# Gated delta rule layer with experts: the last two merge products issued in pairs, the gram products in two parts

## Chip, cores and metric

One core of one Trainium2 chip. The metric is the time of one execution on the device in microseconds (us), the median of several runs. TensorE (PE) multiplies, VectorE (DVE), ScalarE (ACT) and GpSimd (POOL) work on elements, SyncE (SP) issues the DMAs. PE reads from SBUF and writes to PSUM, which has eight banks.

## The reference, cut to what matters

The layer is a gated delta rule attention followed by a mixture of experts, both between layer norms, on 2 sequences of 512 tokens with 256 channels. The attention has 16 key heads with two value heads each, all of 128 channels. Inside a chunk the rule needs the inverse of a unit lower triangular matrix:

```python
M = -jnp.tril(jnp.einsum('bhnik,bhnjk->bhnij', k_beta, k) * decay, k=-1)
T = solve_triangular(eye - M, jnp.broadcast_to(eye, M.shape), lower=True)
v_new = jnp.einsum('bhnij,bhnjd->bhnid', T, v_beta)
attn = jnp.where(lower_incl, jnp.einsum('bhik,bhjk->bhij', q_i, k_i) * dm_i, 0.0)
```

The kernel uses chunks of 128 tokens, so a head has 8 units (2 sequences of 4 chunks) and, with two value heads, 16 matrices of 128 x 128, all float32.

## The kernel before

Everything lies in one function, `build`, with one program for each engine, written out by hand. The engines are tied by semaphores alone; within an engine the order of the program is the order of issue. The loop over the 16 key heads (`body(n, ...)` in each program) works on two or three heads at once: the merges, the recurrence and the output of head n, the projections, convolution, transposes and gram products of head n + 1, and the first projections of head n + 2. `more` says that there is a head n + 1 (so for n = 0 to 14), `most` that there is a head n + 2.

PSUM is split into two rings of four banks. Ring B holds the merge products of head n and all that follows in that head, ring A what belongs to the projections of other heads. A job j of ring B uses bank j % 4; PE counts each filled job in `filled_b`, the engine that empties it counts in `drained_b[j % 4]`. `free_b` waits until the job before in the same bank is drained, `drained_from_b(n, j)` until job j itself is.

**The merges.** The inverse of each matrix is built from inverted 16 x 16 blocks on the diagonal in three doublings. `merge_step` (L613) issues one step for one group g of four matrices: steps 0 to 2 join blocks of 16, steps 3 to 5 blocks of 32, steps 6 and 7 blocks of 64. In steps 6 and 7 only products of 64 x 64 by 64 x 64 are left. Step 6 (L635) reads partitions 0 to 63 and writes partitions 64 to 127, and ACT copies the result to `Xm` (L955). Step 7 (L639) reads that copy on partitions 64 to 127 and writes partitions 0 to 63, and ACT copies the result into `U2`, the finished inverse. A matrix product in float32 appears as two records in the trace, so a step of 16 matrices has 32 records, a group of four has 8.

**The order on PE** (`body`, L776). The eight steps are issued one after another, each for its four groups. Behind step 5 comes `back` (L679): transposes of the normalised keys and queries of head n + 1, which ACT copies to `kqT` (`kq_by_channel`, L922). Behind step 6 comes `gram` (L692): for each of four groups, two units of k k^T and k q^T, 4 records of 128 x 256, 16 in all. Then come step 7 and the recurrence: `recur(n, 0)` waits until the four groups of step 7 are drained, issues the first solve (L728), then the first products of z (L665), and then the local products (L739), which need `vn` from ACT (L982), which in its turn waits for `vd` from DVE (L1272).

**The order on DVE.** After `normalise` (L1186) it runs `n_of` (L1195), which multiplies each gram group by its decays as soon as that group is filled, groups 0 to 3 in order; then `a_of` (L1201), the other half of the same groups; then `silu` for two blocks of v (L1171); then `recur(n, 0)` with `vd`.

**The order on ACT.** `kq_by_channel`, two `half_tanh` (L905), then the copies of steps 6 and 7, group by group, then `vn`.

**Others.** POOL waits until all four groups of `n_of` are done and multiplies them by masks (`n_parts`, L496); SP waits for the same and stores their diagonal blocks (`blocks_out`, L309), loads them back in another layout (L313), and DVE inverts them in the recurrence (L1227).

Of the kernel before, what the change touches and what calls it, by code (L numbers as in the profile page):

```python
# [37 lines left out]
P = 128  # L38
# [17 lines left out]
QKJ, VJ, TR_QK, BACK, GRAM, TR_V, ZJ, JOBS_A = 0, 8, 12, 16, 20, 32, 52, 28  # L56

MERGE, RECUR, OUTPUT, JOBS_B = 0, 32, 60, 68

S_G, S_NEG, S_EG, S_EGL, S_BETA, S_BK, S_NBETA, NSC = 0, 1, 2, 3, 4, 5, 6, 7  # L60

# [57 lines left out]
def build(nc, x_in, w_qkvz, w_ba, conv_w, a_log, dt_bias, norm_w, w_out, router_w, w_gate, w_up, w_down,  # L119
# [4 lines left out]
    with ExitStack() as ctx:  # L124
# [122 lines left out]
        def drained_from_b(eng, n, j):  # L247
            eng.wait_ge(drained_b[j % 4], n * (JOBS_B // 4) + j // 4 + 2)
# [328 lines left out]
        def _(pe):  # L577
# [35 lines left out]
            def merge_step(n, step, g):  # L613
                j = MERGE + step * 4 + g
                out_ = ring_b[j % 4]
                free_b(pe, n, j)
                prev = j - 4
                if step:
                    drained_from_b(pe, n, prev)
                for i in range(4):  # L620
                    m = 4 * g + i
                    o = out_[:, i * P:(i + 1) * P]
                    if step == 0:
                        mm = pe.matmul(o, n16[:, m], T0[:, m], start=True, stop=True)  # L624
                    elif step == 1:
                        mm = pe.matmul(o, Xm[:, m], U0[:, m], start=True, stop=True)  # L626
                    elif step == 3:
                        mm = pe.matmul(o, n32[:, m], T1[:, m], start=True, stop=True)  # L628
                    elif step == 4:
                        mm = pe.matmul(o, Xm[:, m], U1[:, m], start=True, stop=True)  # L630
                    elif step in (2, 5):
                        mm = pe.transpose(o, U1[:, m], ident[:])
                    elif step == 6:

                        mm = pe.matmul(out_[64:P, i * 64:(i + 1) * 64], nmat[0:64, m, 64:P], T1[0:64, m, 0:64],  # L635
                                       start=True, stop=True)
                    else:

                        mm = pe.matmul(out_[0:64, i * 64:(i + 1) * 64], Xm[64:P, m, 0:64], U1[64:P, m, 64:P],  # L639
                                       start=True, stop=True)  # L640
                mm.then_inc(s["filled_b"], 1)


            def proj(h, j):
# [44 lines left out]
                            mm = pe.transpose(ring_a[g][:, c0:c0 + P], src[:, 2 * g + i, :], ident[:])  # L689
                    mm.then_inc(s["filled_a"], 1)  # L690

            def gram(h, parity):  # L692

                for g in range(4):
                    free_a(pe, h, GRAM, g)
                    for i in range(2):
                        u = 2 * g + i
                        mm = pe.matmul(ring_a[g][:, i * 256:(i + 1) * 256], kqT[parity][:, u, 0, :],  # L698
                                       kqT[parity][:, u].rearrange("p x i -> p (x i)"), start=True, stop=True)
                    mm.then_inc(s["filled_a"], 1)  # L700

            def recur(n, c, parity, between):
                if c:

                    for x_ in range(2):
                        j = RJ["state", x_ * CH + c]
                        free_b(pe, n, j)
                        for b in range(B):
                            u = b * CH + c
                            if x_ == 0:  # L710
                                drained_from_b(pe, n, RJ["update", u - 1])
                            mm = pe.matmul(ring_b[j % 4][:, b * 256:(b + 1) * 256], kqT[parity][:, u, x_, :],  # L712
                                           st[:, b], start=True, stop=True)
                        mm.then_inc(s["filled_b"], 1)
                for b in range(B):
                    u = b * CH + c
                    j = RJ["solve", u]
                    free_b(pe, n, j)
                    if c and b == 0:
                        pe.wait_ge(s["w_done"], n * (CH - 1) + c)  # L720
                    elif c:
                        drained_from_b(pe, n, RJ["state", c])
                    elif b == 0:
                        for g in range(4):
                            drained_from_b(pe, n, MERGE + 28 + g)
                    for r in range(R):
                        rhs = w_[:, b, r] if c else v[:, u * R + r]
                        mm = pe.matmul(ring_b[j % 4][:, r * D:(r + 1) * D], U2[:, u * R + r], rhs,  # L728
                                       start=True, stop=True)
                    mm.then_inc(s["filled_b"], 1)  # L730
                if between:
                    between[0]()
                for b in range(B):
                    u = b * CH + c
                    j = RJ["local", u]
                    free_b(pe, n, j)
                    drained_from_b(pe, n, RJ["solve", u])
                    for r in range(R):
                        mm = pe.matmul(ring_b[j % 4][:, r * D:(r + 1) * D], attn[parity][:, u * R + r], vn[:, b, r],  # L739
                                       start=True, stop=True)  # L740
                    mm.then_inc(s["filled_b"], 1)
                for b in range(B):
                    u = b * CH + c
                    if c < CH - 1:
                        j = RJ["update", u]
                        free_b(pe, n, j)
                        pe.wait_ge(s["vd_done"], n * (UNITS - B) + c * B + b + 1)
                        pe.matmul(ring_b[j % 4][:, 0:256], khat[parity][:, u], vd[:, b].rearrange("p r d -> p (r d)"),
                                  start=True, stop=True).then_inc(s["filled_b"], 1)
                if len(between) > 1:  # L750
                    between[1]()
# [23 lines left out]

            def body(n, parity, more, most):  # L776

                for step in range(8):
                    if more:
                        for j in {0: (4, 5), 1: (6,), 2: (7,)}.get(step, ()):  # L780
                            proj(n + 1, j)
                        if step == 3:
                            by_token(n + 1, TR_QK, 0)
                    if step == 0:
                        pe.wait_ge(s["n_ready"], (n + 1) * 8 + 1)
                        pe.wait_ge(s["t0_loaded"], (n + 1) * 16 * NB)
                    if step == 1:
                        pe.wait_ge(s["u0_loaded"], (n + 1) * 16 * NB)
                    for g in range(4):
                        merge_step(n, step, g)  # L790
                    if more and step == 5:
                        back(n + 1, 1 - parity)
                    if more and step == 6:
                        gram(n + 1, 1 - parity)
                z = [lambda g=g: z_by_token(n, g) for g in range(4)]
                qk = [lambda j=j: proj(n + 2, j) for j in range(4)] if most else []
                recur(n, 0, parity, z[0:2])
                recur(n, 1, parity, z[2:4])
                recur(n, 2, parity, qk[0:2])
                recur(n, 3, parity, qk[2:3])  # L800
                gated_by_channel(n, 0)
                output(n, 0)
                for do in qk[3:4]:
                    do()
                gated_by_channel(n, 1)
                output(n, 1)
                if more:
                    by_token(n + 1, TR_V, 4)
# [62 lines left out]
        def _(a):  # L871
# [73 lines left out]
            def merge(n, step):  # L945
                for g in range(4):
                    ms = slice(4 * g, 4 * g + 4)
                    filled_b(a, n, MERGE + 4 * step + g)
                    whole = ring_b[g][:].rearrange("p (m i) -> p m i", m=4)
                    left = ring_b[g][:, 0:256].rearrange("p (m i) -> p m i", m=4)  # L950
                    dst, src = {0: (Xm[:, ms], whole), 3: (Xm[:, ms], whole), 2: (T1[:, ms], whole),
                                5: (T1[0:64, ms, 0:64], whole[0:64, :, 0:64]),
                                6: (Xm[64:P, ms, 0:64], left[64:P]),
                                7: (U2[0:64, ms, 64:P], left[0:64])}[step]
                    a.activation(dst, src, ACT.Copy).then_inc(drained_b[g], 1)  # L955

            def recur(n, c):

# [43 lines left out]
            def body(n, parity, more, most):  # L1002
# [14 lines left out]
                if more:  # L1017
                    kq_by_channel(n + 1, 1 - parity)
                    half_tanh(n + 1, 6)
                    half_tanh(n + 1, 7)  # L1020
                merge(n, 6)
                merge(n, 7)
                recur(n, 0)
                z_tanh(n, 0, more)
                z_tanh(n, 1, more)
# [498 lines left out]
```

## Time and profile before

| What | Value |
|---|---|
| time, median of 3 runs | 1668.67 us (1668.16 to 1670.02) |
| the profiled execution's own time | 1669.8 us |
| its span, first to last instruction | 1668.1 us |
| mean granted TensorE clock | 0.942 of full speed |
| instructions | 24485 |

A record of PE is one pass of a matmul (PEld: its load of weights); passes are pipelined, so records of one group overlap and the pace is read from the starts. In the timeline a line is a run of like instructions: start, length from the first start to the last end, and how long the engine was idle before it. In the chain of waits a line starts where the chain comes to it and ends where it goes on.

### The profile page before, as it was taken

What the parts mean: (1) busy time and instruction counts of PE and PEld (TensorE: products, weight loads), DVE (VectorE), ACT (ScalarE), POOL (GpSimd) and SP (SyncE); (2) the same over time, 40 slices, a digit from 0 to 9 for tenths busy, and PEclk for the clock granted to TensorE, in tenths of its full rate; (3) what the DMA queues carried; (4) which work ended last, traced back from release to release, by engine and by line L of the source; (5) the groups of instructions that cost most, each with busy time, mean ns of one, the idle gap of its engine ahead of it and who ended that gap; (6) DMA issues with size and microseconds to landing.
All of it is one profiled execution on the core that took longest, in us unless ns stands there. A gap on an engine that the chain in (4) does not pass through costs nothing.

```text
span 1668.1 us, 24485 instructions
## 1 busy us (share of the span) xinstructions
PE 1431.5 (86%) x8440; PEld 1139.9 (68%) x8440; DVE 1234.4 (74%) x2550; ACT 758.1 (45%) x1758; POOL 615.9 (37%) x557
## 2 busy tenths in 40 slices
PE   4559998989998999999999989899999999893995
PEld 3237686877777776868676868777776868683553
DVE  3677878788787869696978787887878696545556
ACT  1435554545464645464645546454646464350110
POOL 2243526162525353444435262625253534312000
PEclk9779999999999999999999999999999999997998
DMA  1121101111111111111101011111111110102010
GB/s 31 48 50 35 37 23 44 24 39 33 39 33 39 33 39 32 39 32 39 32 15 37 22 44 25 39 32 39 33 39 33 39 26 7 26 5 59 19 38 26
DMA packets 173273, 55.19 MB, mean 33 GB/s; under 512 B 108288, under 2 KB 173056, under 8 KB 173152
## 3 DMA queue, kind: packets, MB, share of 16 engines
q1 hardware_dynamic: 173152, 53.62, 13.4%
q8 instruction: 71, 1.16, 0.3%
q14 instruction: 50, 0.41, 0.1%
HBM read 46.11 MB, written 7.47 MB: 32 GB/s over the span
## 4 chain that ended last, share of the span: by engine, by line
PE 63%; DVE 28%; POOL 4%; issue 2%; ACT 2%; DMA 0%; POOLq 0%; DVEq 0%; ACTq 0%
PE bank L654 8%; DVE prod L1227 5%; PE bank L665 5%; PE bank L846 4%; PE bank L772 4%; DVE y L1161 4%; PE bank L739 4%; DVE y L1171 4%; PE bank L698 4%; PE bank L630 3%; PE bank L712 3%; PE bank L628 3%; PE bank L626 3%; PE bank L624 3%; PE bank L728 3%; DVE attn L1210 2%
## 5 line engine op out<-in xcount | busy, mean ns | idle before, releaser
L1161 DVE SCALAR_TENSOR_TENSOR y<-bank,taps_v,y 128x511 f32<-128x511 f32 (+2 forms) x192 | 142.2, 747 | 53.5 <-ACT y L898 48.9
L510 POOL TENSOR_TENSOR Xm<-Xm,gz 128x512 f32<-128x512 f32 x64 | 86.1, 1354 | 175.0 <-DVE Xm L1284 164.0
L1161 DVE SCALAR_TENSOR_TENSOR y<-bank,taps_qk,y 128x511 f32<-128x511 f32 (+2 forms) x192 | 140.7, 746 | 13.4 <-ACT y L898 8.9
L772 PE MATMUL bank<-Wo,T 128*128 128x256 f32 x512 | 132.6, 417 | 5.0 <-ACT T L999 5.0
L500 POOL TENSOR_TENSOR n<-nmat,merge 128x512 f32<-128x512 f32 x64 | 85.8, 1375 | 125.9 <-DVE nmat L1210 125.9
L654 PE MATMUL bank<-xnT,Wqk 128*128 128x512 f32 x256 | 122.0, 604 | 9.8 <-DMA Wqk<-L_attn_W_qkvz_dram 8.2
L475 POOL TENSOR_TENSOR rr<-ss,l_consts 128x16 f32<-128x16 f32 x16 | 3.5, 221 | 343.1 <-DVE ss L1183 343.1
L1227 DVE TENSOR_TENSOR prod<-ublk,nblk 128x4 f32<-128x4 f32 (+6 forms) x224 | 124.8, 557 | 6.2
L772 PEld LDWEIGHTS bank<-Wo,T 128*128 128x128 f32 x512 | 105.8, 213 | 26.1 <-issue 10.1
L1171 DVE SCALAR_TENSOR_TENSOR y<-th,y 128x512 f32<-128x512 f32 x128 | 116.9, 950 | 7.6 <-ACT th L905 7.4
L665 PE MATMUL bank<-Wz,xnT 128*128 128x256 f32 x512 | 121.4, 380 | 0.0
L654 PE MATMUL bank<-xnT,Wv 128*128 128x512 f32 x256 | 119.3, 600 | 0.3 <-DVE y L1161 0.2
L739 PEld LDWEIGHTS bank<-vn,attn 128*128 128x128 f32 x512 | 76.7, 220 | 61.6 <-issue 60.8
L739 PE MATMUL bank<-vn,attn 128*128 128x128 f32 x512 | 81.4, 310 | 41.1 <-ACT vn L982 41.1
L982 ACT ACTIVATE vn<-bank,sc_b 128x128 f32<-128x128 f32 x256 | 73.3, 373 | 73.8 <-DVE vd L1272 73.8
L1210 DVE TENSOR_TENSOR nmat<-bank,dec 128x256 f32<-128x256 f32 x128 | 48.3, 419 | 78.0 <-PE bank L698 74.0
L665 PEld LDWEIGHTS bank<-Wz,xnT 128*128 128x128 f32 x512 | 96.8, 194 | 12.8
L712 PE MATMUL bank<-st,kqT 128*128 128x256 f32 x384 | 92.3, 383 | 9.6 <-DVE st L1297 9.6
L955 ACT ACTIVATE Xm<-bank 128x512 f32<-128x512 f32 (+1 forms) x192 | 90.8, 528 | 18.4 <-PE bank L624 16.4
L905 ACT ACTIVATE th<-y 128x512 f32<-128x512 f32 x128 | 77.6, 636 | 40.4 <-DVE y L1161 40.3
L913 ACT ACTIVATE th<-bank 128x512 f32<-128x512 f32 x64 | 38.5, 601 | 126.1 <-PE bank L665 126.1
L712 PEld LDWEIGHTS bank<-st,kqT 128*128 128x128 f32 x384 | 70.3, 190 | 32.3 <-DVE Xm L1284 19.3
(181 smaller groups left out, 3343.2 us busy)
## 6 DMA issues: line engine op xcount, KB each, us to landing
dec<-decay_rows SPq DMA_DIRECT2D x32, 512.0 KB, 5.2
Wqk<-L_attn_W_qkvz_dram SPq DMA_DIRECT2D x16, 256.0 KB, 2.9
Wv<-L_attn_W_qkvz_dram SPq DMA_DIRECT2D x16, 256.0 KB, 6.0
UT<-inv_blocks SPq DMA_DIRECT2D x256, 16.0 KB, 2.0
Wz<-L_attn_W_qkvz_dram SPq DMA_DIRECT2D x16, 256.0 KB, 3.5
Wo<-L_attn_W_out_dram SPq DMA_DIRECT2D x16, 256.0 KB, 3.8
attn<-_attn_hidden_states_dram SPq DMA_DIRECT2D x2, 1024.0 KB, 5.6
raw_blocks<-nmat SPq DMA_DIRECT2D x128, 16.0 KB, 1.7
```

The lines of the kernel that those rows point to most:

```text
L500: po.tensor_tensor(dst[:, ms], nmat[:, ms], mask[:].unsqueeze(1).to_broadcast([P, 4, P]), ALU.mult).then_inc(s["n_ready"], 1)
L510: po.tensor_tensor(core[:, ms], core[:, ms], gz[:, ms], ALU.mult).then_inc(s["x_gated"], 1)
L654: mm = pe.matmul(ring_a[j % 4][:], w[:, k], xnT[:, k, b * S:(b + 1) * S], start=(k == 0), stop=(k == KT - 1))
L665: mm = pe.matmul(ring_a[g][:, i * 256:(i + 1) * 256], xnT[:, k, u * P:(u + 1) * P], Wz[:, k], start=(k == 0), stop=(k == KT - 1))
L712: mm = pe.matmul(ring_b[j % 4][:, b * 256:(b + 1) * 256], kqT[parity][:, u, x_, :], st[:, b], start=True, stop=True)
L739: mm = pe.matmul(ring_b[j % 4][:, r * D:(r + 1) * D], attn[parity][:, u * R + r], vn[:, b, r], start=True, stop=True)
L772: mm = pe.matmul(ring_b[OUTJ[k] % 4][:, i * 256:(i + 1) * 256], xT[:, 4 * g + 2 * i + r], Wo[:, r], start=(r == 0), stop=(r == R - 1))
L955: a.activation(dst, src, ACT.Copy).then_inc(drained_b[g], 1)
L1161: t = d.scalar_tensor_tensor(y[:, j, back:], ring_a[j % 4][:, 0:S - back], tap_of(TAPS - 1 - back, j), y[:, j, back:], ALU.mult, ALU.add)
L1171: d.scalar_tensor_tensor(y[:, j], th[:, j % 2], 1.0, y[:, j], ALU.add, ALU.mult).then_inc(s["act_done"], 1)
L1210: t = d.tensor_tensor(dst[:, ms], kk[:, i, which, :].unsqueeze(1).to_broadcast([P, R, P]), by[:, ms], ALU.mult)
L1227: ds.did(d.tensor_tensor(pv, ublk[:, 0:i, 0:i], nblk[:, 0:i, i].unsqueeze(1).to_broadcast([P, i, i]), ALU.mult))
```

## The change

PE's loop over the steps ends at step 5. Steps 6 and 7 become jobs of a new helper, `last_merge`, which is given one or two groups of kind x (step 6) or u (step 7). With two, the waits of both stand first, and then the matrices of both are issued alternately: one of x, one of u, four times. The numbers of the jobs, and so their banks, come from a table `LAST`. The order is now x0, x1, gram groups 0 and 1, x2 with u0, x3 with u1, gram groups 2 and 3, u2, u3. ACT drains the eight groups in the order of their jobs. Nothing else on DVE, POOL or SP differs.

```diff
+LAST = {("x", 0): 24, ("x", 1): 25, ("x", 2): 26, ("u", 0): 27, ("x", 3): 28, ("u", 1): 29, ("u", 2): 30, ("u", 3): 31}
...
+            def last_merge(n, *parts):
+
+                for kind, g in parts:
+                    free_b(pe, n, LAST[kind, g])
+                    if kind == "u":
+                        drained_from_b(pe, n, LAST["x", g])
                     else:
-                        mm = pe.matmul(out_[0:64, i * 64:(i + 1) * 64], Xm[64:P, m, 0:64], U1[64:P, m, 64:P],
-                                       start=True, stop=True)
-                mm.then_inc(s["filled_b"], 1)
+                        drained_from_b(pe, n, MERGE + 20 + g)
+                for i in range(4):
+                    for kind, g in parts:
+                        m = 4 * g + i
+                        out_ = ring_b[LAST[kind, g] % 4]
+                        if kind == "x":
+                            mm = pe.matmul(out_[64:P, i * 64:(i + 1) * 64], nmat[0:64, m, 64:P], T1[0:64, m, 0:64],
+                                           start=True, stop=True)
+                        else:
+                            mm = pe.matmul(out_[0:64, i * 64:(i + 1) * 64], Xm[64:P, m, 0:64], U1[64:P, m, 64:P],
+                                           start=True, stop=True)
+                        if i == 3:
+                            mm.then_inc(s["filled_b"], 1)
...
-            def gram(h, parity):
-
-                for g in range(4):
+            def gram(h, parity, parts=range(4)):
+
+                for g in parts:
...
-                            drained_from_b(pe, n, MERGE + 28 + g)
+                            drained_from_b(pe, n, LAST["u", g])
...
-                for step in range(8):
+                for step in range(6):
...
-                    if more and step == 6:
-                        gram(n + 1, 1 - parity)
+                last_merge(n, ("x", 0))
+                last_merge(n, ("x", 1))
+                if more:
+                    gram(n + 1, 1 - parity, (0, 1))
+                last_merge(n, ("x", 2), ("u", 0))
+                last_merge(n, ("x", 3), ("u", 1))
+                if more:
+                    gram(n + 1, 1 - parity, (2, 3))
+                last_merge(n, ("u", 2))
+                last_merge(n, ("u", 3))
...
+            def last_merge(n):
+                for (kind, g), j in LAST.items():
+                    ms = slice(4 * g, 4 * g + 4)
+                    filled_b(a, n, j)
+                    rows = slice(64, P) if kind == "x" else slice(0, 64)
+                    dst = Xm[64:P, ms, 0:64] if kind == "x" else U2[0:64, ms, 64:P]
+                    a.activation(dst, ring_b[j % 4][rows, 0:256].rearrange("p (m i) -> p m i", m=4), ACT.Copy
+                                 ).then_inc(drained_b[j % 4], 1)
...
-                merge(n, 6)
-                merge(n, 7)
+                last_merge(n)
```

## Rows read from the trace of the kernel before

**Rows 1.** The chain of waits, heads 7 and 8: start us, us, what.

```profile
778.56 2.52 DVE attn L1210 x8
...
781.13 3.46 DVE y L1171 x2
...
795.71 0.89 PE bank L739 x8
...
803.11 2.09 DVE prod L1227
```

**Rows 2.** The timeline of all engines, head 7: start us, us, what, idle before.

```profile
773.96 1.20 ACT L955 ACTIVATE Xm<-bank 64x256 f32<-64x256 f32 x4
775.29 3.27 DVE L1210 TENSOR_TENSOR nmat<-bank,dec 128x256 f32<-128x256 f32 x8 [4.66 <-PE bank L698]
777.70 2.08 PE L639 MATMUL bank<-U,Xm 64*64 64x64 f32 x32
785.78 2.05 PE L739 MATMUL bank<-vn,attn 128*128 128x128 f32 x8 [2.59 <-ACT vn L982]
```

**Rows 3.** The timeline of PE at the seams of step 6 and gram, head 7.

```profile
771.73 0.27 PE L689 MATMUL bank<-ident,khat 128*128 128x128 f32 x1
771.84 0.27 PE L689 MATMUL bank<-ident,qhat 128*128 128x128 f32 x1
772.04 0.56 PE L635 MATMUL bank<-T,nmat 64*64 64x64 f32 x6
773.67 0.45 PE L635 MATMUL bank<-T,nmat 64*64 64x64 f32 x5
774.05 1.13 PE L698 MATMUL bank<-kqT 128*128 128x256 f32 x4
776.74 1.03 PE L698 MATMUL bank<-kqT 128*128 128x256 f32 x4
```

**Rows 4.** The timeline of the last head (15), seam of steps 6 and 7, with ACT.

```profile
1469.93 1.78 ACT L955 ACTIVATE Xm<-bank 64x256 f32<-64x256 f32 x4 [0.23 <-PE bank L635]
1470.90 0.27 PE L639 MATMUL bank<-U,Xm 64*64 64x64 f32 x1
1470.95 0.22 PE L635 MATMUL bank<-T,nmat 64*64 64x64 f32 x1
1471.01 0.22 PE L639 MATMUL bank<-U,Xm 64*64 64x64 f32 x1
...
1471.73 1.66 ACT L955 ACTIVATE U<-bank 64x256 f32<-64x256 f32 x4
```

**Rows 5.** Who waited for whom, whole span: us in total, times, longest us.

```profile
POOL Xm L510 <- DVE Xm L1284: 164.0, 16, 42.6
```

**Rows 6.** Stretches: from:to, length, busy us of PE, PEld, DVE, ACT, POOL, clock, DMA.

```profile
782.30:785.70 3.40, 0.89 (x5) 0.44 (x3) 2.95 (x4) 0.69 (x3) 3.40 (x4) 1.00 0.32 79
785.74:789.10 3.36, 3.32 (x12) 3.08 (x13) 1.23 (x3) 0.90 (x3) 3.36 (x3) 0.50 1.00 284
734.54:737.90 3.36, 3.36 (x12) 2.56 (x13) 3.29 (x6) 2.03 (x4) 1.09 (x3) 0.50 0.36 33
1406.98:1410.30 3.32, 3.23 (x12) 2.99 (x13) 1.14 (x3) 0.94 (x3) 3.32 (x4) 0.50 0.03 7
1441.10:1444.45 3.35, 2.14 (x9) 1.65 (x10) 0.00 (x0) 0.71 (x2) 2.26 (x3) 0.50 0.36 33
1444.55:1447.85 3.30, 3.30 (x9) 2.58 (x9) 0.00 (x0) 0.56 (x1) 0.00 (x0) 0.50 0.34 32
```

**Rows 7.** The timeline of PE in heads 0, 1, 6 and 14.

```profile
165.51 1.20 PE L739 MATMUL bank<-vn,attn 128*128 128x128 f32 x8 [2.58 <-ACT vn L982]
...
239.19 2.08 PE L635 MATMUL bank<-T,nmat 64*64 64x64 f32 x32
...
734.43 2.08 PE L758 MATMUL bank<-ident,Xm 128*128 128x128 f32 x8 [2.63 <-POOL Xm L516]
...
1393.33 2.08 PE L635 MATMUL bank<-T,nmat 64*64 64x64 f32 x32
```

More of the change, by code:

```diff
@@ L632, in merge_step @@
                         mm = pe.transpose(o, U1[:, m], ident[:])
-                    elif step == 6:
-                        mm = pe.matmul(out_[64:P, i * 64:(i + 1) * 64], nmat[0:64, m, 64:P], T1[0:64, m, 0:64],
-                                       start=True, stop=True)
-                    else:
-                        mm = pe.matmul(out_[0:64, i * 64:(i + 1) * 64], Xm[64:P, m, 0:64], U1[64:P, m, 64:P],
-                                       start=True, stop=True)
-                mm.then_inc(s["filled_b"], 1)
+                mm.then_inc(s["filled_b"], 1)
[4 more added lines that the diff above has]
+                        drained_from_b(pe, n, LAST["x", g])
+                    else:
+                        drained_from_b(pe, n, MERGE + 20 + g)
[10 more added lines that the diff above has]
+                        if i == 3:
+                            mm.then_inc(s["filled_b"], 1)
             def proj(h, j):
@@ L949, in merge @@
                     whole = ring_b[g][:].rearrange("p (m i) -> p m i", m=4)
-                    left = ring_b[g][:, 0:256].rearrange("p (m i) -> p m i", m=4)
                     dst, src = {0: (Xm[:, ms], whole), 3: (Xm[:, ms], whole), 2: (T1[:, ms], whole),
-                                5: (T1[0:64, ms, 0:64], whole[0:64, :, 0:64]),
-                                6: (Xm[64:P, ms, 0:64], left[64:P]),
-                                7: (U2[0:64, ms, 64:P], left[0:64])}[step]
+                                5: (T1[0:64, ms, 0:64], whole[0:64, :, 0:64])}[step]
                     a.activation(dst, src, ACT.Copy).then_inc(drained_b[g], 1)
+            def last_merge(n):
[6 more added lines that the diff above has]
+                                 ).then_inc(drained_b[j % 4], 1)
             def recur(n, c):
```

## Prediction

> **What bounds the kernel now.** I read the page first; its shares are averages over stages, so they price nothing here. The chain of waits does, over the stretch of head 7 that the change touches (heads count from 0). It runs on TensorE through the transposes of `back`, the 32 records of step 6 and the 16 of `gram`, and then leaves PE: the last products of `n_of`, eight of `a_of` in 2.52 us, two `silu` of 1.73 each on DVE [rows 1], `vd`, `vn` on ACT, and back to PE at L739 in 785.78. Step 7 isn't on it, and the timeline says why [rows 2]: it is issued behind gram, with the solve and the first z products behind it, and when these are done PE still stands idle 2.59 us for `vn`. DVE in its turn waited 4.66 us for the first gram group. So **the last gram product sets the stretch**: what PE does ahead of it counts in full, what it does behind it has 2.6 us to spare.
>
> **The parts of the change**, counted from the start of step 6 (772.04) to that of the last gram record.
>
> *Before.* The last four records of gram, from 776.74, take 1.03 with 0.38 of the last one's own [rows 3]: three steps of 0.216, and the last starts at 777.39, which is 5.35 after 772.04.
>
> *Pace of a 64x64 record.* Five in 0.45, of which 0.22 is the last one's own: steps of 0.058. The first is 0.05 dearer (six in 0.56, so 0.34 for five steps) [rows 3]. Sixteen records are 0.93.
>
> *Changes of shape.* From a 128x128 record to a 64x64 one 0.20 passes (771.84 to 772.04), where transposes come 0.11 apart (771.73 to 771.84): 0.09, and the 0.05 above. From 64x64 to gram 0.15 (773.90 to 774.05) for 0.058: 0.09, and the first gram record takes 0.10 more than the others (1.13 against 1.03) [rows 3]. The change goes to 64x64 and back once more per head: **0.33 us**.
>
> *The paired step.* Does a record on one quarter hold up one on the opposite quarter? One place of this trace shows both: in the last head nothing stands between steps 6 and 7, and at their seam records of L639 start at 1470.90 and 1471.01 around one of L635 at 1470.95 [rows 4], while each line keeps its own step of about 0.058. So 32 alternating records should last as 16 do, 0.93; I add 0.06, the one record by which the second quarter starts late. Bounds: not below 0.93, since x2 and x3 share a quarter; not above 1.87, all 32 in turn. I take the low end, that of the only rows of both quarters.
>
> *After.* x0 and x1, to the start of gram: 2.01 (772.04 to 774.05 [rows 3]) less 0.93 = 1.08. Two gram groups, to the pair: 3.65 (774.05 to 777.70 [rows 2, 3]) less eight records of 0.216 = 1.92. The pairs: 1.08 + 0.06 = 1.14. Two gram groups, to their last record: 0.216 + 0.10 + 6 x 0.216 = 1.62. Sum 5.76 against 5.35: the last gram record comes **0.41 us later**, with bounds of 0.35 (no late start) and 1.28 (pairs in turn). A gain is excluded: all of x, all of gram and two more changes of shape stay ahead of it. What moves ahead, u0 and u1, cost nothing where it stood.
>
> *`n_of` in two parts.* Its first two groups can start 0.93 sooner, but it takes all four in order with `a_of` behind, so DVE waits again, for group 2. A group costs DVE 0.8 (3.27 for four [rows 2]) and PE 0.86: there is no backlog to save. Nothing.
>
> *u2 and u3 behind gram.* The last u record moves from 5.35 + 0.31 + 0.05 + 31 x 0.058 = 7.51 to 5.76 + 0.31 + 0.05 + 15 x 0.058 = 6.99 (0.31: 777.39 to 777.70). Solve and z come 0.5 earlier, into idle time: nothing, but PE's idle time before L739 grows from 2.59 to 2.59 + 0.52 + 0.41 = 3.5.
>
> *New waits.* u0 waits for the drain of x0. ACT begins the drains at 773.96 and takes 0.30 for each [rows 2], so x0 is out at 774.26; the pair begins at 775.04 (772.04 + 1.08 + 1.92). Cover 0.8; without it gram's second half and all of DVE behind it would be late by as much. POOL's masks and SP's block stores, which wait for the last `n_of`, move by 0.41: the blocks' first use on DVE is at 803.11 [rows 1], 24 us on, and POOL idles 164.0 us, 10 a head, before its next job [rows 5]. No DMA is added.
>
> *A rule weighed: emptying PSUM.* In the paired step ACT must drain two groups of x (0.30) and two of u (0.41 [rows 4]), 1.4 us, which PE fills in 1.0; in heads 0 to 14 the second half of gram covers the rest. In the last head there is no gram, and ACT sets the pace: eight drains from 1469.93 take 2.8 and end at 1472.8, against 1473.4 now [rows 4]. That is 0.6 gained once. The Trainium skill (TensorEngine Tiling (Array Packing), PSUM Bottleneck) warns that packing speeds up TensorE but not the emptying of PSUM, which may become the limit. By that rule each head would run at ACT's pace, 0.4 us later in each; by the rows it is so in the last head alone.
>
> *Sum without the clock.* 15 heads x 0.41 - 0.6 = +5.6.
>
> **What the clock does with a delay.** The granted clock is 0.50 (1.2 GHz) from 785.74, after PE had worked 0.89 of 3.40 us, and again from 734.54 [rows 6], after it idled 2.63 for POOL [rows 7]. The first of these stretches catches L739 at 2.05 us [rows 2], which takes 0.89 at full clock [rows 1]; half of the 3.4 us, 1.7, is what one costs a busy PE. They return every 88.75 us ((1406.98 - 785.74)/7 [rows 6]). Step 6 starts 13.70 ahead of its stretch in head 7 and 13.65 in head 14; in head 1 (239.19) it was 14.05 ahead of 785.74 - 6 x 88.75 = 253.24 [rows 3, 6, 7]: the heads drifted into step with the low stretches and stay there. The rows give a reason: PE that comes later finds less of the low stretch left and gets half its lateness back. With a lateness L at L739, L/2 is left; the second stretch begins about 0.09 after PE (734.43 against 734.50 to 734.54 [rows 6, 7]) and returns (L/2 - 0.09)/2 more. In step again, the lateness carried from head to head is S = L/4 + 0.045 with L = S + 0.41: S = 0.20, L = 0.61. So the delay is paid **once, as 0.2 us**, and not 15 times.
>
> **Forecast.** 0.2 - 0.6 = -0.4. The profiled execution took 1669.8 (span 1668.1, 1.7 around it), 1.1 above the median of 1668.67; the same sum there gives 1669.4. On the median: **1668.3 us**, its own range 1666 to 1671. About 0.2%, 3.3 us, is what a measurement of this kernel can tell from no change.
>
> **Rivals.**
>
> 1. *The delay isn't given back* (slower; 0.25). PE now starts at most 0.08 into the low stretch (785.78, after 785.70 [rows 2, 6]) and would start about 0.65 into it. In the low stretch at 1441.10 it worked only 2.14 of 3.35 us, so came 1.2 late, and the next stretch was at 0.50 too [rows 6]. 0.65 lies between, a little nearer to the case in which the clock rose. From there on the delay runs through: 15 x 0.41 - 0.6 = +5.6, **1674.3**, and some us more where a second low stretch follows.
> 2. *The low stretch at L739 is missed* (faster; 0.14). In head 0 the same idle time, 2.58, ended at 165.51 with L739 at 1.20 [rows 7], full clock. A head that lies so saves 1.7 - 0.41 = 1.3: 19 us in 15 heads, 6 (**1662**) in a third of them. Against it: the idle time grows by 0.9, and a head that comes earlier falls back into step.
> 3. *The quarters take turns* (slower; 0.06): the change doesn't do what it says. The rows show overlap for a few records at a seam, not for sixteen. If loads of weights share one path, the pairs cost 1.87, the delay is 1.28 a head, and 15 x 1.28 - 0.6 = +18.6 gives **1687**, less what the clock returns. Against it stands the seam [rows 4]. The Trainium skill (TensorE: Matmul & The Clock Gate, LDWEIGHTS) puts a load at its columns over 1.2 ns: an estimate of 53 ns for 64, by which 32 loads in turn would take 1.7 us. The seam decides against it: two lines of 0.058 run there at once.
>
> **How the numbers follow.** Forecast 0.55, rivals 0.25, 0.14 and 0.06. Faster 0.14 (rival 2), same 0.55, slower 0.31 (rivals 1 and 3). The range, 1662 to 1677, takes in the forecast, rival 1 with some low stretches and a third of rival 2; it leaves out rival 3 and the rest of rival 2.
>
> **What would show it.** After the change: L639 and L635 alternating, 32 records in 1.0 us (1.9 is rival 3); the last gram record 5.7 to 5.8 after the start of step 6; DVE idle between the second and third group of `n_of`; PE idle 3.5 before L739; heads still 88.7 to 88.8 apart, as the low stretches. Heads 89.1 apart are rival 1, below 88.4 rival 2. I am wrong if the last gram record isn't later, or if heads leave the step of the clock.

## The result: slower by 0.42%, and the profile after

The changed kernel takes 1675.45 us (median of 6 runs, 1673.51 to 1676.82) against 1668.41 (6 runs of the kernel before in the same sessions, 1664.96 to 1672.20): ratio 1.0042, 95% interval 1.0031 to 1.0053, so 7.0 us slower. The profiled execution took 1674.94 us, its span is 1673.2. The forecast of no change was wrong, though the time lies in its range.

Two expressions recur. A low stretch is one in which the granted clock is 0.50. Step 6 reads partitions 0 to 63 and writes 64 to 127, step 7 the other way round; the text says that they work on opposite quarters of the array.

The chain of waits of the changed kernel in head 7, from step 6 to the local products (start us, us, what; L650 is step 6, L713 gram, L1238 `n_of` and `a_of`, L1199 `silu`, L754 the local products):

```profile
773.76 1.07 PE bank L650 x16
774.83 1.93 PE bank L713 x8
...
777.84 1.94 PE bank L713 x8
779.77 0.02 issue
779.80 0.76 DVE nmat L1238 x2
780.55 2.65 DVE attn L1238 x8
783.20 3.37 DVE y L1199 x2
...
787.77 2.05 PE bank L754 x8
```

The timeline of the same stretch, with the pairs (L653 is step 7) and the idle time before each run:

```profile
773.69 1.14 PE L650 MATMUL bank<-T,nmat 64*64 64x64 f32 x16
776.79 0.22 PE L650 MATMUL bank<-T,nmat 64*64 64x64 f32 x1
776.80 0.22 PE L653 MATMUL bank<-U,Xm 64*64 64x64 f32 x1
776.85 0.22 PE L650 MATMUL bank<-T,nmat 64*64 64x64 f32 x1
776.86 0.22 PE L653 MATMUL bank<-U,Xm 64*64 64x64 f32 x1
777.77 1.99 PE L713 MATMUL bank<-kqT 128*128 128x256 f32 x8
778.93 1.62 DVE L1238 TENSOR_TENSOR nmat<-bank,dec 128x256 f32<-128x256 f32 x4 [1.39 <-PE bank L713]
787.77 2.05 PE L754 MATMUL bank<-vn,attn 128*128 128x128 f32 x8 [3.52 <-ACT vn L1011]
```

Four things are to be seen. The pairs overlap fully: on each quarter a record starts every 0.06 us, the two quarters are 0.01 apart, and all 32 records pass from 776.69 to 777.77, change of shape included. That is 1.08, as long as 16 records take by themselves (773.69 to 774.76 at step 6). The local products come 787.77 - 773.69 = 14.08 after the start of step 6, against 785.78 - 772.04 = 13.74 [rows 2, 3]: **0.34 later**. DVE waits 1.39 between the halves of `n_of`. And PE's idle time has grown from 2.59 to **3.52**.

The granted clock, in stretches of head 7 and head 9 (from:to, length, busy us of PE, PEld, DVE, ACT, POOL, then clock, DMA share, GB/s), where [rows 6] has the same of before:

```profile
783.70:787.20 3.50, 0.55 (x3) 0.14 (x1) 3.50 (x4) 0.20 (x1) 3.50 (x3) 1.00 0.25 47
787.22:790.60 3.38, 2.83 (x11) 2.68 (x12) 0.87 (x3) 1.41 (x5) 3.38 (x4) 0.50 1.01 249
790.64:793.00 2.36, 2.36 (x13) 2.08 (x12) 1.44 (x3) 0.10 (x1) 0.74 (x1) 1.00 0.71 198
...
964.72:968.10 3.38, 2.76 (x11) 2.62 (x12) 0.93 (x3) 1.47 (x5) 3.38 (x4) 0.50 0.90 266
968.13:971.50 3.37, 3.37 (x10) 2.65 (x9) 1.44 (x3) 0.00 (x0) 0.80 (x1) 0.50 0.45 132
971.55:975.00 3.45, 3.45 (x21) 2.91 (x20) 1.57 (x6) 1.75 (x6) 0.00 (x0) 1.00 0.00 0
```

In head 7 PE comes 0.55 into the low stretch (787.77 against 787.22), and the clock is back at 790.64. In head 9 it comes 0.62 in (965.34), and the clock stays at 0.50 for a second stretch. The same happens in head 0 (local products at 163.23, clock at 0.50 from 162.6 to 169.3), where the kernel before had no low stretch at the local products at all [rows 7].

Distances from the start of step 0 in one head to that in the next, for heads 0 to 13, in us, worked out from the timelines (e1 to e8 are the experiments below):

```
before  87.4 88.9 88.8 88.8 88.8 88.8 88.8 88.8 88.9 88.7 88.7 88.7 88.8 88.7
after   91.0 89.3 89.1 88.9 88.8 88.8 88.8 88.8 88.8 91.0 89.3 89.1 88.9 88.7
e2      87.6 89.0 88.8 88.8 88.8 88.7 88.8 88.7 88.8 87.9 89.2 89.0 88.9 87.9
e4      87.7 89.1 88.9 88.8 88.0 89.2 89.0 88.8 88.8 87.9 89.2 89.0 88.9 87.9
e5      87.7 89.1 88.9 88.8 88.8 88.7 88.7 88.8 88.8 88.0 89.2 89.0 88.9 88.0
e6      90.6 89.2 88.9 88.8 88.8 88.8 88.8 88.8 88.9 88.7 88.7 88.7 88.8 88.7
e8      90.7 88.9 88.8 88.8 88.8 88.8 88.8 88.8 88.8 88.7 88.7 88.7 88.8 88.7
e1      93.8 92.2 92.2 92.2 92.2 92.2 92.2 92.2 92.2 92.1 92.2 92.2 92.2 92.1
```

The loss is not spread over the heads. From the start of step 0 in head 0 to that in head 15 the profiled execution takes 7.6 us more (1333.40 against 1325.77); head 0 has 3.6 of it, head 9 2.3, heads 1 and 10 behind them 1.1 together. In between, heads last 88.75 as before, with the delay in each of them. The whole profiled execution is only 5.1 longer (1674.94 against 1669.8), because the part ahead of head 0, in which the two kernels do not differ, took 122.95 us in it and 125.57 before. Its length differs among the profiled executions (120.4 to 125.6 in the kernels of the table), so what follows compares heads with heads, and times by the medians.

What tips head 9 can be seen in part. Head 8 lasts a little longer than head 7 in the kernel before (88.85 against 88.75), in the changed one (88.82 against 88.75) and in e1, e2, e5, e6 and e8 as well, by 0.06 to 0.10; PE waits 0.71 instead of 0.57 for DVE's `st` there (896.70 against 807.81 in the timeline of before). In the changed kernel this is enough to bring PE from 0.55 into the low stretch to 0.62.

### The profile page after: what moved, and what is told of

Its sections match the earlier page's. It is cut to its first block, busy times and chain, and to the rows that moved or that the text cites. A ratio compares the mean times of both kernels' runs of the same rounds, so it can differ in the third digit from the quotient of the medians.

```text
span 1673.2 us, 24485 instructions
## 1 busy us (share of the span) xinstructions
PE 1422.6 (85%) x8440; PEld 1125.0 (67%) x8440; DVE 1234.2 (74%) x2550; ACT 761.2 (45%) x1758; POOL 615.9 (37%) x557
## 4 chain that ended last, share of the span: by engine, by line
PE 63%; DVE 28%; POOL 4%; issue 2%; ACT 2%; DMA 0%; POOLq 0%; DVEq 0%; ACTq 0%
PE bank L669 8%; PE bank L680 5%; DVE prod L1255 5%; PE bank L787 4%; PE bank L869 4%; PE bank L713 4%; DVE y L1189 4%; PE bank L754 4%; DVE y L1199 3%; PE bank L632 3%; PE bank L727 3%; PE bank L630 3%; PE bank L628 3%; PE bank L626 3%; PE bank L743 3%; DVE attn L1238 2%
## 5 line engine op out<-in xcount | busy, mean ns | idle before, releaser
L754 PE MATMUL bank<-vn,attn 128*128 128x128 f32 x512 | 82.2, 312 | 55.1 <-ACT vn L1011 55.1
L754 PEld LDWEIGHTS bank<-vn,attn 128*128 128x128 f32 x512 | 77.5, 221 | 75.6 <-issue 74.7
L1199 DVE SCALAR_TENSOR_TENSOR y<-th,y 128x512 f32<-128x512 f32 x128 | 117.0, 951 | 7.8 <-ACT th L928 7.6
L1238 DVE TENSOR_TENSOR nmat<-bank,dec 128x256 f32<-128x256 f32 x128 | 48.4, 420 | 84.1 <-PE bank L713 81.7
L690 PE MATMUL bank<-ident,y 128*128 128x128 f32 x512 | 67.9, 281 | 26.2 <-DVE y L1189 25.1
```

Of the source, the lines that this page charges most:

```text
L1199: d.scalar_tensor_tensor(y[:, j], th[:, j % 2], 1.0, y[:, j], ALU.add, ALU.mult).then_inc(s["act_done"], 1)
L1238: t = d.tensor_tensor(dst[:, ms], kk[:, i, which, :].unsqueeze(1).to_broadcast([P, R, P]), by[:, ms], ALU.mult)
```

## The experiments

### Undoing one part: e1 and e2

e1 keeps the pairs and puts gram behind them in one part; e2 keeps the two parts and issues x0 to x3 and u0 to u3 without pairs (its table `LAST` follows that order).

```diff
# e1
                 last_merge(n, ("x", 1))
-                if more:
-                    gram(n + 1, 1 - parity, (0, 1))
                 last_merge(n, ("x", 2), ("u", 0))
                 last_merge(n, ("x", 3), ("u", 1))
                 if more:
-                    gram(n + 1, 1 - parity, (2, 3))
+                    gram(n + 1, 1 - parity)
# e2
...
-                last_merge(n, ("x", 2), ("u", 0))
-                last_merge(n, ("x", 3), ("u", 1))
+                last_merge(n, ("x", 2))
+                last_merge(n, ("x", 3))
...
+                last_merge(n, ("u", 0))
+                last_merge(n, ("u", 1))
                 last_merge(n, ("u", 2))
```

> The changed kernel with the gram products in one part again, behind the two pairs: x0, x1, x2 with u0, x3 with u1, gram 0 to 3, u2, u3. Theory (the two extra changes of shape delay the last gram record by 0.34 us a head, the heads run in step with the low stretches of the clock, and a small delay is given back until PE comes too late in a low stretch, which then costs one more of 3.4 us): no extra change of shape, so the last gram record 5.35 to 5.45 us after the start of step 6, heads 88.7 to 88.8 apart, time as before or up to 0.6 us less, 1668. Rival A (the pairs or the new order of drains do the harm): the last gram record still 5.7, time 1675. Rival B (starting two groups of n_of early should have helped, and only the pairs' late start spoils it): slower than the changed kernel.

> The changed kernel without pairs: x0, x1, gram 0 and 1, x2, x3, gram 2 and 3, u0 to u3, each by itself. Theory: the extra changes of shape alone, 0.33 us a head, last gram record about 5.65 to 5.7 after the start of step 6; the same pattern of heads 88.75 apart with one or two of 91, time 1672 to 1677. Rival A (the pairs do the harm): back to 1668.

Both expectations of the theory fell. e1 took 1717.04 us, ratio 1.0294 (1.0280 to 1.0307). Part of it was an oversight: without gram ahead of the pairs, u0 waits for ACT, as the timeline of e1, head 7, shows, so the last gram record comes 1.5 late:

```profile
793.35 1.14 PE L650 MATMUL bank<-T,nmat 64*64 64x64 f32 x16
794.07 1.17 ACT L926 ACTIVATE th<-y 128x512 f32<-128x512 f32 x2
795.26 0.65 ACT L981 ACTIVATE Xm<-bank 64x256 f32<-64x256 f32 x2
795.79 0.24 PE L650 MATMUL bank<-T,nmat 64*64 64x64 f32 x1 [1.29 <-ACT Xm L981]
```

A delay of 1.5 does not make 3.4 a head, though, which is what the distances of 92.2 against 88.8 show. Rival B named the direction, slower than the changed kernel; but with this delay in it, e1 says nothing on an early start of `n_of`. e2 took 1667.71, ratio 1.0000 (0.9990 to 1.0010): the last gram record 31.90 after the start of step 0, exactly as in the changed kernel (before: 31.56), at no cost. **The two extra changes of shape delay the last gram record by 0.34 a head, and this delay alone costs nothing.** So the loss comes with the pairs, as rival A said; e5 below shows by what.

### The delay by itself: e4 and e8

The kernel before, with the first matrix of step 6 computed three (e4) or thirteen (e8) more times in heads 0 to 14; the result is the same.

```diff
-                for i in range(4):
+                for i in ([0] * 3 if step == 6 and g == 0 and n < NK - 1 else []) + [0, 1, 2, 3]:
```

> The kernel before with the first matrix of step 6 computed three more times in heads 0 to 14: six more 64x64 records, 0.35 us, no change of shape, no pair, gram in one part. Theory: a delay of that size ahead of gram is all the change does, so this kernel behaves as the changed one: last gram record 5.7 after the start of step 6, heads 88.75 apart with one or two of 91, time 1673 to 1677. Rival (the delay is given back in every head, as predicted): 1668 to 1669. Rival (it runs through): 15 x 0.35, 1673.7, with heads evenly 89.1 apart.

> The kernel before with 26 more 64x64 records ahead of gram in heads 0 to 14, 1.5 us, idle time 2.6 as before. It has the delay of the kernel with gram in one part behind the pairs (1.5 us, 3.2 us a head dearer, two low stretches of 3.4 and 6.8 us in each head) without its long idle time. New theory: in many heads the idle time lies so that the low stretch before the local products isn't met, which gives back 1.7 for 1.5: 1663 to 1680. Rival (a delay of 1.5 us costs a whole step of 3.4 us a head whatever the idle time): 1717. Rival (it runs through): 1691.

e4: 1669.40 us, ratio 1.0002 (0.9993 to 1.0011), with the last gram record at 31.90: the rival that the delay is given back, which is the prediction's own mechanism, holds. e8, inside the range of its theory: 1671.94, ratio 1.0022 (1.0012 to 1.0032): fifteen delays of 1.52, 22.8 us in all, cost 4.3. Stretches of e8, head 7, and its local products:

```profile
783.50:786.90 3.40, 1.13 (x9) 1.16 (x10) 2.14 (x4) 1.63 (x5) 3.40 (x4) 1.00 0.33 80
786.95:790.30 3.35, 3.35 (x18) 2.94 (x17) 1.87 (x4) 0.60 (x1) 2.43 (x2) 1.00 0.96 275
...
785.77 1.20 PE L739 MATMUL bank<-vn,attn 128*128 128x128 f32 x8 [2.59 <-ACT vn L982]
```

The local products run at full clock, 1.20 for eight records against 2.05 [rows 2], in heads 1 to 14: the low stretch there is not met any more, which by the prediction's estimate gives back 1.7 for 1.5, and the heads still last 88.75. In the profiled execution only head 0 is longer (90.7).

### The idle time: e5 and e6

e5 is the changed kernel with the first matrix of u3 computed eight more times, behind the last gram record; e6 is the kernel before with half of step 7 left out, so it does not compute the layer.

```diff
# e5, in last_merge
-                for i in range(4):
+                more_of_u3 = [0] * 8 if parts == (("u", 3),) and n < NK - 1 else []
+                for i in more_of_u3 + [0, 1, 2, 3]:
# e6, in merge_step
-                for i in range(4):
+                for i in ((2, 3) if step == 7 and n < NK - 1 else (0, 1, 2, 3)):
```

> The changed kernel, unchanged ahead of the last gram record, with the first matrix of u3 computed eight more times in heads 0 to 14: 16 records, 0.93 us of work that nothing needs, in PE's idle time before the local products. New theory (the delay of 0.34 us is given back as long as PE's idle time before it is 2.6 us, as the kernels with the split alone and with the added records show; the pairs moved 0.9 us of work out of that idle time, and with 3.5 us idle a late PE meets the whole low stretch and sometimes a second one): idle 2.6 again, no stretch of 6.8 us before the last head, time 1667 to 1670, though more work is done. Rival (the pairs do harm elsewhere, on ACT, PSUM or DVE): still 1675.

> The kernel before with half of step 7 left out in heads 0 to 14 (two matrices of each group aren't multiplied, so their inverse is unfinished): 16 records less behind gram, idle time 3.5 us instead of 2.6, no delay of the last gram record. New theory: the idle time alone costs little, since PE comes at the start of the low stretch as before and nothing makes it later: 1667 to 1671. Rival (the long idle time by itself brings the second low stretch): 1675 or more.

e5: **1667.93 us**, ratio 1.0001 (0.9992 to 1.0010). Work that nothing needs takes the whole loss away: pairs, parts, banks and drains are those of the change, the delay too, and only PE's idle time is 2.59 again. Between the starts of heads 0 and 15 no low stretch lasts longer than 3.4 but the one in head 14 that the kernel before has too [rows 6], and in heads 9 and 13 the low stretch at the local products is missed. The timeline and the stretches of e5, heads 7 and 9 (L755 is the local products):

```profile
785.46 2.04 PE L755 MATMUL bank<-vn,attn 128*128 128x128 f32 x8 [2.59 <-ACT vn L1012]
963.03 1.20 PE L755 MATMUL bank<-vn,attn 128*128 128x128 f32 x8 [2.59 <-ACT vn L1012]
...
781.40:784.88 3.48, 1.47 (x7) 0.95 (x5) 3.48 (x4) 0.19 (x1) 3.48 (x3) 1.00 0.26 45
784.92:788.30 3.38, 2.84 (x11) 2.69 (x12) 0.85 (x3) 1.40 (x5) 3.38 (x4) 0.50 0.96 279
...
958.90:962.37 3.47, 1.54 (x8) 1.01 (x6) 3.47 (x4) 0.11 (x1) 3.47 (x3) 1.00 0.24 50
962.41:965.80 3.39, 2.77 (x17) 2.59 (x18) 2.03 (x6) 1.48 (x5) 3.39 (x4) 1.00 0.81 241
```

PE comes as late as in the changed kernel (785.46, 0.54 after 784.92). But its idle time is shorter, so ahead of it PE had worked 1.47 where the changed kernel had 0.55, and in head 9, a little later still, 1.54: there the clock stayed at 1.00 and the head was 0.8 shorter. With 3.52 idle a late PE slips the other way, into a second low stretch.

e6: 1671.37 us, ratio 1.0021 (1.0011 to 1.0030), between theory and rival: the idle time alone costs 3.7 us by the medians. In its profiled execution head 0 is longer, 90.6 instead of 87.4, and the others are as before. The local products of head 0, and its stretches:

```profile
162.34 2.05 PE L739 MATMUL bank<-vn,attn 128*128 128x128 f32 x8 [3.41 <-ACT vn L982]
...
158.10:161.50 3.40, 0.83 (x4) 0.38 (x3) 3.40 (x4) 0.00 (x0) 3.40 (x3) 1.00 0.23 38
161.58:164.90 3.32, 2.56 (x10) 2.50 (x11) 1.08 (x3) 1.62 (x5) 3.32 (x4) 0.50 0.79 234
165.00:168.30 3.30, 3.30 (x9) 2.63 (x8) 1.44 (x3) 0.00 (x0) 0.94 (x1) 0.50 0.59 170
```

That is the second low stretch again, with no delay ahead of it. Head 0 of the kernel before began 3.2 later (125.57 against 122.40), so it is not a like comparison; e4 comes closer. There head 0 begins at 122.29, PE idles 2.59, and behind 2.00 of work in 3.40 (158.00 to 161.40) the local products at 162.59 run at full clock, 1.20 for eight records. The earlier start hides the loss in the profiled executions, 1670.3 in e6 and 1669.0 in e8 (head 0 from 120.77) against 1669.8 before. That the 3.7 and 4.3 us of the medians lie in head 0 in the other executions too is not shown.

The kernels by delay and idle time (medians; the kernel before took 1668.6 in the session of e1 to e4, 1667.6 in that of e5 to e8):

| delay of the last gram record | idle 2.6 | idle 3.4 to 3.5 |
|---|---|---|
| 0 | 1668 (before) | 1671.4 (e6) |
| 0.34 | 1667.7, 1669.4, 1667.9 (e2, e4, e5) | 1675.5 (after) |
| 1.5 | 1671.9 (e8) | 1717.0 (e1) |

The last cell is the plainest. In e1 PE comes some 0.7 into the low stretch in each head (head 7: 808.59, 0.69 after 807.90), after 0.67 of work in 3.45, and each time a second one follows:

```profile
804.40:807.85 3.45, 0.67 (x4) 0.24 (x2) 3.45 (x4) 0.03 (x1) 3.45 (x3) 1.00 0.24 42
807.90:811.25 3.35, 2.66 (x10) 2.54 (x11) 1.01 (x3) 1.55 (x5) 3.35 (x4) 0.50 0.86 257
811.35:814.70 3.35, 3.35 (x10) 2.63 (x9) 1.44 (x3) 0.00 (x0) 0.85 (x1) 0.50 0.45 132
```

### What the stretch is really worth: e3 and e7

If what stands ahead of the last gram record sets the stretch, all of step 6 can leave it. `n_of` overwrites what step 6 reads, so `a_of` goes first on DVE and `n_of` waits for step 6, group by group. e3 does this to the kernel before, e7 to the changed one.

```diff
                     if more and step == 5:
                         back(n + 1, 1 - parity)
-                    if more and step == 6:
                         gram(n + 1, 1 - parity)
...
             def n_of(h):
                 d.wait_ge(s["decn_done"], h + 1)
                 for g in range(4):
-                    filled_a(d, h, GRAM, g)
-                    times_decays(g, nmat, decn, 0).then_inc(s["nmat_done"], 1)
+                    if h:
+                        filled_b(d, h - 1, MERGE + 24 + g)
+                    times_decays(g, nmat, decn, 0).then_inc(drained_a[g], 1)
             def a_of(h, parity):
                 for g in range(4):
-                    times_decays(g, attn[parity], dec, 1).then_inc(drained_a[g], 1)
+                    filled_a(d, h, GRAM, g)
+                    times_decays(g, attn[parity], dec, 1)
...
-                    n_of(n + 1)
                     a_of(n + 1, 1 - parity)
+                    n_of(n + 1)
```

(POOL and SP wait for the four `drained_a` in place of `nmat_done`, and ahead of the loop `a_of(0, 0)` stands before `n_of(0)` too.)

> The kernel before with all gram products ahead of step 6, and on DVE a_of ahead of n_of (n_of overwrites what step 6 reads, so it now waits for step 6, group by group). Theory: what stands ahead of the last gram record sets the stretch; 32 records of step 6 (2.0 us) leave it, n_of's last group now ends at about 778.6 instead of a_of at 781.1, so L739 comes about 2.4 us earlier, PE idles less than 0.5 us before it, and the low stretch there doesn't come, 1.7 us more: heads 84.6 to 85.4 apart, time 1607 to 1618. Rival (the clock plays no part in the sum): 2.4 us a head, 1632. Rival (DVE or POOL set the head's time): no change, 1668.

> The kernel with all gram products ahead of step 6 and a_of ahead of n_of, with the pairs of the change (x0, x1, x2 with u0, x3 with u1, u2, u3 behind gram). There the chain runs through steps 6 and 7 on PE to the solve, so u0 and u1 in the shade of x2 and x3 take 0.9 us off PE; but vn is ready only 0.1 to 0.2 us before PE is. Theory: the local products come at most 0.2 us earlier and PE idles about 0.8 us: 0 to 5 us faster than without pairs, 1595 to 1600. Rival (PE alone sets it): 14 us faster, 1586.

e3: **1599.58 us, ratio 0.9591 (0.9573 to 0.9608)**, more than expected: heads last 83.1 to 85.4. The expectation of 84.6 to 85.4 did not count on heads without any low stretch; of heads 0 to 13, four have none and last 83.1 to 83.2, six have one of 3.4 and last 84.3 to 84.5, four have one of 6.8 and last 85.3 to 85.4. The chain of e3 in head 6 (L701 gram, L638 and L642 steps 6 and 7, L731 the solve, L668 z, L742 the local products) no longer passes through DVE, and PE doesn't idle before the local products:

```profile
660.42 3.46 PE bank L701 x16
663.88 1.83 PE bank L638 x29
...
665.88 1.70 PE bank L642 x29
667.61 0.39 ACT U L957
667.99 0.14 issue
668.13 1.13 PE bank L731 x8
669.26 1.73 PE bank L668 x8
670.99 1.01 PE bank L742 x8
```

e7: 1602.28 us, ratio 0.9603 (0.9584 to 0.9622); the intervals of e3 and e7 overlap, so the pairs give nothing there either. Neither the theory's reason (`vn`) nor the rival held: the solve starts no earlier (4.45 after the start of step 6, against 4.32 in e3), since ACT has eight groups to drain, and u2 waits for ACT (timeline of e7, head 6; L653 is step 6, L656 step 7, L746 the solve):

```profile
665.07 0.84 ACT L983 ACTIVATE Xm<-bank 64x256 f32<-64x256 f32 x2 [2.27 <-PE bank L653]
667.61 0.65 PE L656 MATMUL bank<-U,Xm 64*64 64x64 f32 x8 [0.16 <-ACT Xm L983]
668.29 0.38 ACT L983 ACTIVATE U<-bank 64x256 f32<-64x256 f32 x1 [0.16 <-PE bank L656]
668.81 1.13 PE L746 MATMUL bank<-v,U 128*128 128x128 f32 x8 [0.56 <-ACT U L983]
```

ACT's eight drains take 3.6 us, from 665.07 to 668.67, of which ACT is busy for 3.0; in e3 PE needs 3.7 for steps 6 and 7 without any pair, so there was nothing to win. Here the Trainium skill's warning that emptying PSUM may become the limit (TensorEngine Tiling (Array Packing), PSUM Bottleneck) agrees with the trace.

## Why the prediction was wrong, point by point

- **The last gram product sets the stretch: right.** Its delay of 0.34 reaches the local products undiminished (14.08 against 13.74), and e3 shows the other direction.
- **The delay: right kind, a little too large.** 0.41 was forecast, 0.34 measured. The term that was off most is the late start of the second quarter, 0.06: it is 0.01. The full overlap, taken from the seam of the last head, was right, and so was the price of two more changes of shape (0.33; e2 has it alone, 31.90 against 31.56).
- **The clock gives a delay back: right, for the idle time that the kernel before has.** e2, e4 and e5 carry 0.34 in 15 heads, 5.1 us, and cost nothing that can be measured; e8 carries 22.8 and costs 4.3. PE stands 0.54 into the low stretch in e5 (head 7), near the 0.61 forecast as the point of balance.
- **"Solve and z come 0.5 earlier, into idle time: nothing" is the step that failed.** Its size was right, 3.5 forecast and 3.52 measured, but idle time of PE was not free. The forecast let the clock return half of a lateness and took the idle time for a matter of rival 2 alone. In fact the longer idle time decides to which side a late head slips: past the low stretch at 2.59 (e5, heads 9 and 13), into a second one at 3.52 (the change, heads 0 and 9). e5 shows it by undoing nothing but this: the time is back at that of the kernel before. e6, with the idle time and no delay, costs 3.7 where the change costs 7.0. The lateness forecast for the point of balance, 0.61, left no room either: after PE that came 0.55 late (head 7) the clock was back, after 0.62 (head 9) it was not. The sign that the prediction set for itself, heads that leave the step of the clock, came in heads 0 and 9.
- **Rival 1** had nearly the time, 1674.3, and named the second low stretch, but as a delay that runs on, 0.41 in each head. What was seen is two heads 3.6 and 2.3 longer, and e2 and e4 show that the delay doesn't run on.
- **Rival 2** is not seen in the changed kernel. It is in e2, e4 and e5, in heads 9 and 13 (head 4 too in e4), which are 0.8 shorter, and there it is part of what gives the delay back.
- **The last head: wrong.** A gain of 0.6 was forecast; the local products there come 25.02 after the start of step 0, against 24.90. ACT's drains were priced from runs of one kind (0.30 each for x, 0.41 for u). In the changed kernel a drain of u behind one of x, or of x behind one of u, comes 0.40 after it in all 48 cases. In the last head x2, u0, x3 and u1 start at 1476.15, 1476.55, 1476.95 and 1477.35. ACT did not wait for PE between them: the last product of u1 ended at 1476.72, its drain began at 1477.35. With two waits for PE the eight take 3.6 instead of the 2.8 assumed. Why drains of two kinds in turn are slower was not tested.
- Left open: why head 8 is longer in so many kernels, and so tips head 9, what sets the point at which head 0 meets the clock, and where the other runs of the changed kernel, 1673.5 to 1676.8, lose their time; they have no profile.

## What to carry to other kernels

Work moved off an engine's busy stretch into its idle time, or overlapped behind something else, lengthens an idle time somewhere; where the traces show that engine's clock falling after such a time, price the idle time as well as the path. Before overlapping two small steps, look for what stands ahead of the record that the next engine waits for, and whether it needs to: letting `a_of` go ahead of `n_of` freed gram of step 6, and e3 as a whole gave 69 us, where the pairs gave nothing. Where loops fall into step with the clock, small delays cost nothing and then several us at once, so an experiment that adds a known delay, or fills a known gap, tells more than another reading of the chain.

## What the runs showed that was not expected

- Adding work made a kernel faster: 0.93 us of repeated products a head brings the changed kernel from 1675.45 (ratio 1.0042) to 1667.93 (1.0001).
- 1.5 us of delay on the chain of 15 heads costs 4.3 us with 2.6 us of idle time (e8) and 48 with 3.5 (e1, which has the pairs as well).
- Records on opposite quarters of the array start 0.01 apart and both keep their pace of 0.058.
- Drains of 64 x 256 by ACT come down to 0.27 apart when both are of step 6, 0.28 when both are of step 7, and 0.40 when they are of different steps, even if the next one stands ready.
